# A four-stage network on eight cores: the first attention unit split by pairs of heads and reordered, and the coupling matrix split beside GRU steps

### What is the reference?

```python
# x: (64, 32, 256), cond: (64, 256)
def L0(x):                                    # 16 heads of 128, modulated by cond
    x1 = ln(x) * (1.0 + scale1) + shift1      # ada = cond @ ada_w + ada_b
    q, k, v = split(x1 @ qkv_w + qkv_b)
    attn = softmax(einsum('bthd,bshd->bhts', q, k) * DH ** -0.5)
    attn_out = einsum('bhts,bshd->bthd', attn, v).reshape(...) @ out_w + out_b
    x = x + gate1 * attn_out
    x2 = ln(x) * (1.0 + scale2) + shift2
    return x + gate2 * (gelu(x2 @ ffn_w1 + ffn_b1) @ ffn_w2 + ffn_b2)
def L1(x): ...                                # GRU cell over 32 steps
def L2(x): ...                                # block keys, softmax over 8 blocks, layernorm
def L3(x):                                    # RK4 over 32 steps, four products each
    i_couple = tanh(q) @ coupling.T
    dq = q - q ** 3 / 3.0 - p + drive + i_couple + bias
    ...
x = x + L0(x); x = x + L1(x); x = x + L2(x); x = x + L3(x)
```

### What was edited?

In the first unit the query and key weights are split in two parts: the columns of heads 0 and 1 first, then those of heads 2 and 3, on ScalarE (`early_hi`) and VectorE (`early_lo`, `first_low`). ScalarE evicts the first query ahead of the first unit's value weights, and makes all high parts of the second unit's weights behind the first unit's last query; the high part of the value weights of chunk 1 comes behind the copy of the second half of V, which moves from VectorE to ScalarE for this unit. VectorE makes the low part of the second unit's key weights of chunk 1 (`second_k`, from GpSimd) and that of its value weights of chunk 0 one key later; the softmaxes of units 0 and 1 are normalised ahead of the next unit's first key, and their transposes are split around keys. The query and key projections of a unit's first head wait for their own weights each. GpSimd splits the second unit of output weights in the third unit, and the coupling matrix in eight pieces of 64 columns beside GRU steps 0, 1, 2, 4 and 11 to 14, where it did so in one piece ahead of the FFN's weights. Left out of the diff is only the declaration of three semaphores.

```diff
@@ -66,6 +66,7 @@
 ADA_ORDER = (SCALE1, SHIFT1, GATE1, SCALE2, SHIFT2, GATE2)
 
 
+TWO_HEADS = (slice(0, 2 * DH), slice(2 * DH, HU * DH))
 SOFT = ("max", "sub", "sum", "recip", "norm", "tr0", "tr1", "tr2", "tr3")
 GRU_PE = ("r", "hn", "z")
 GRU_ACT = ("r", "i_n", "z", "n", "zc")
@@ -108,6 +109,8 @@
 HALF = TOK // 2
 
 TAIL = (14, 6)
+
+J_STEPS = (0, 1, 2, 4, 11, 12, 13, 14)
 
 CHUNK = 512
 
@@ -393,6 +396,8 @@
                         if u == 2:
 
                             sp.wait_ge(*((first_k, 1) if kc else (first_v, 1)))
+                        if u == 3 and kc:
+                            sp.wait_ge(second_k, 1)
                     sp.dma_start(flat(raw[:, s, kc, :, :]), qkv_w[u, :, kc, :]).then_inc(ld_w[s][kc], 16)
 
             def load_wo(u):
@@ -465,13 +470,16 @@
 
             def project_qk(u, h):
                 s, n = u % 2, HU * u + h
-                if h == 0 and u:
-                    pe.wait_ge(wlo0, 3 * u + 1)
-                    pe.wait_ge(wlo1, 3 * u - 1)
+                if h == 2 and not u:
+                    pe.wait_ge(wlo0, 2)
+                    pe.wait_ge(first_q, 1)
+                    pe.wait_ge(first_k, 1)
                 hs_ = slice(h * DH, h * DH + DH)
                 for t, (banks, ev, v_ev) in enumerate(((QB, q_ev, va_ev), (KB, k_ev, vd_ev))):
 
                     if h == 0 and u:
+                        pe.wait_ge(wlo0, 3 * u + t)
+                        pe.wait_ge(*((second_k, 1) if u == 1 and t else (wlo1, 3 * u - 2 + t)))
                         pe.wait_ge(v_ev, u)
                     elif n >= 2:
                         pe.wait_ge(ev, n - 1)
@@ -483,20 +491,18 @@
 
                 hs_ = slice(0, DH)
                 pe.wait_ge(xhi, 2 * KC)
-                halves = ((QB, 1, first_q), (KB, 2, first_k))
-                for t, (banks, kc0, kc1) in enumerate(halves):
+                for t, banks in enumerate((QB, KB)):
                     to = ps[:, banks[0], 0:TOK]
-                    pe.wait_ge(whi0, t + 1)
-                    pe.wait_ge(first_hi, t + 1)
+                    pe.wait_ge(early_hi, KC * (t + 1))
                     for c in range(KC):
                         pe.matmul(to, W_hi[:, 0, c, t, hs_], x_hi[:, c, :], start=c == 0, stop=False)
                     for c in range(KC):
                         pe.wait_ge(xlo, 2 * c + 2)
                         pe.matmul(to, W_hi[:, 0, c, t, hs_], x_lo[:, c, :], start=False, stop=False)
-                for t, (banks, kc0, kc1) in enumerate(halves):
+                for t, banks in enumerate((QB, KB)):
                     to = ps[:, banks[0], 0:TOK]
                     for c in range(KC):
-                        pe.wait_ge(*((kc1, 1) if c else (wlo0, kc0)))
+                        pe.wait_ge(early_lo, KC * t + c + 1)
                         r = pe.matmul(to, W_lo[:, 0, c, t, hs_], x_hi[:, c, :], start=False, stop=c == KC - 1)
                     r.then_inc(qk_mm, 1)
 
@@ -922,7 +928,7 @@
             pe.matmul(variances(1), ones[:, :], yt2[:, PARTS[1], 0, :], start=True, stop=True).then_inc(l_pe, 1)
 
 
-            pe.wait_ge(jsp, 2)
+            pe.wait_ge(jsp, 2 * len(J_STEPS))
             for t in range(T):
                 for k in (1, 2, 3, 4):
                     def product(bank, c, kk, part, w_, first=False, last=False, many=1):
@@ -1023,20 +1029,25 @@
             act.wait_ge(consts, 1)
             norm(1)
             for third in range(3):
+                if third == 2:
+                    query(0, 0)
                 act.wait_ge(ld_first[third], 16)
-                act.activation(W_hi[:, 0, 0, third, :], raw[:, 0, 0, third, :], ACT.Copy).then_inc(whi0, 1)
-                act.activation(W_hi[:, 0, 1, third, :], raw[:, 0, 1, third, :], ACT.Copy).then_inc(first_hi, 1)
+                if third < 2:
+                    for c in range(KC):
+                        act.activation(W_hi[:, 0, c, third, TWO_HEADS[0]], raw[:, 0, c, third, TWO_HEADS[0]], ACT.Copy).then_inc(early_hi, 1)
+                own = TWO_HEADS[1] if third < 2 else slice(0, HU * DH)
+                for c in range(KC):
+                    act.activation(W_hi[:, 0, c, third, own], raw[:, 0, c, third, own], ACT.Copy).then_inc(first_hi if c else whi0, 1)
                 if third == 0:
                     for c in range(KC):
                         for i in range(2):
                             high(c, i, (mod_pool, 5 + i) if c else (modn, 5 + i))
             for u in range(NU):
                 for h in range(3):
-                    query(u, h)
+                    if u or h:
+                        query(u, h)
                     if u == 0:
-                        if h:
-                            weights_high(1, h - 1)
-                            weights_high1(1, h - 1)
+                        continue
                     elif u + 1 < NU:
                         weights_high(u + 1, h)
                         weights_high1(u + 1, h)
@@ -1059,14 +1070,20 @@
                     out_high(u - 1, 0)
                 query(u, 3)
                 if u == 0:
-                    weights_high(1, 2)
-                    weights_high1(1, 2)
+                    for third in range(3):
+                        weights_high(1, third)
+                    for third in range(2):
+                        weights_high1(1, third)
                 if u:
                     out_high(u - 1, 1)
                 value(u)
                 if u:
                     out_high(u - 1, 2)
                 exp(u)
+                if u == 0:
+                    act.wait_ge(v_mm, 2)
+                    act.activation(V[:, 0, 1, :], ps[:, VB[1], :], ACT.Copy).then_inc(vd_ev, 1)
+                    weights_high1(1, 2)
                 if u:
                     out_high(u - 1, 3)
             for h in range(HU):
@@ -1319,26 +1336,46 @@
             for i in range(2):
                 dve.wait_ge(modn, 3 + i)
                 modulate(0, i, SHIFT1, Ad)
-            weights_low(0, 0)
+            def first_low(third, c, part, made, count, done):
+
+                own = TWO_HEADS[part]
+                dve.wait_ge(made, count)
+                TT(W_lo[:, 0, c, third, own], raw[:, 0, c, third, own], W_hi[:, 0, c, third, own], Su).then_inc(done, 1)
+
+            for c in range(KC):
+                first_low(0, c, 0, early_hi, c + 1, early_lo)
             for c in range(KC):
                 for i in range(2):
                     low(2 * c + i + 1, c, i)
-            dve.wait_ge(first_hi, 1)
-            TT(W_lo[:, 0, 1, 0, :], raw[:, 0, 1, 0, :], W_hi[:, 0, 1, 0, :], Su).then_inc(first_q, 1)
-            weights_low(0, 1)
-            dve.wait_ge(first_hi, 2)
-            TT(W_lo[:, 0, 1, 1, :], raw[:, 0, 1, 1, :], W_hi[:, 0, 1, 1, :], Su).then_inc(first_k, 1)
+            for c in range(KC):
+                first_low(1, c, 0, early_hi, KC + c + 1, early_lo)
+            for third, last in enumerate((first_q, first_k)):
+                first_low(third, 0, 1, whi0, third + 1, wlo0)
+                first_low(third, 1, 1, first_hi, third + 1, last)
 
             for u in range(NU):
                 if u:
                     soft_sum(u - 1)
+                if u == 1:
+                    soft_norm(0)
+                    soft_turn(0, range(2))
+                if u == 2:
+                    soft_norm(1)
                 key(u, 0)
-                if u:
+                if u == 1:
+                    soft_turn(0, range(2, BT))
+                elif u == 2:
+                    ada_add(ADA_UNIT[u])
+                    soft_turn(u - 1, range(2))
+                elif u:
                     soft_norm(u - 1)
-                    if u in ADA_UNIT:
-                        ada_add(ADA_UNIT[u])
+                    ada_add(ADA_UNIT[u])
                 key(u, 1)
-                if u:
+                if u == 1:
+                    weights_low(1, 2)
+                elif u == 2:
+                    soft_turn(u - 1, range(2, BT))
+                elif u:
                     soft_turn(u - 1, range(BT))
                 key(u, 2)
                 if u == NU - 1:
@@ -1361,11 +1398,14 @@
                 if u:
                     out_low(u - 1, 1)
                 soft_a(u)
+                if u == 0:
+                    dve.wait_ge(whi1, 2)
+                    TT(W_lo[:, 1, 1, 1, :], raw[:, 1, 1, 1, :], W_hi[:, 1, 1, 1, :], Su).then_inc(second_k, 1)
                 if u:
                     out_low(u - 1, 2)
-                value(u)
-                weights_low(u + 1, 2)
                 if u:
+                    value(u)
+                    weights_low(u + 1, 2)
                     out_low(u - 1, 3)
             for h in range(HU):
                 out_low(NU - 1, h)
@@ -1739,18 +1779,14 @@
                         pool.wait_ge(hi_, n)
                         TT(W_lo[:, 0, kc, third, :], raw[:, 0, kc, third, :], W_hi[:, 0, kc, third, :], Su).then_inc(done, 1)
                     continue
-                for third in range(3):
```

(23 more changed lines are left out.)

### What did one profiled run look like?

One profiled execution on the slowest core, in us unless ns is written; L12 is line 12 of the kernel. 1 busy time (PEld: TensorE's weight loads), 2 busy tenths in 40 slices (PEclk: granted clock), 3 DMA queues, 4 the chain that ended last, 5 costly groups with the idle time before them and its releaser, 6 DMA issues.

```text
span 283.5 us, 13464 instructions; the slowest of 8 cores (282.4 to 283.5 us)
## 1 busy us (share of the span) xinstructions
PE 269.4 (95%) x5355; PEld 224.2 (79%) x5355; DVE 225.7 (80%) x1355; ACT 119.5 (42%) x561; POOL 143.5 (51%) x390
## 2 busy tenths in 40 slices
PE   8879999999999999999998899999999999999996
PEld 8756687878888988899997677878778787787775
DVE  4847758667777666655556999999999999999996
ACT  3558445445287354334344524333332333323221
POOL 3639929999443246455531254544443444343342
DMA  6996999230000000000000000000000000000000
GB/s 132 302 321 219 268 297 344 99 112 2 0 3 0 5 3 2 6 2 5 5 6 2 2 3 2 3 13 4 3 5 5 13 2 3 5 13 3 6 2 13
DMA packets 5439, 15.86 MB, mean 56 GB/s; under 512 B 1024, under 2 KB 1664, under 8 KB 5248
## 3 DMA queue, kind: packets, MB, share of 16 engines
q1 hardware_dynamic: 4816, 14.42, 16.2%
q10 hardware_dynamic: 560, 0.58, 1.0%
HBM read 14.74 MB, written 0.26 MB: 53 GB/s over the span
## 4 chain that ended last, share of the span: by engine, by line
PE 44%; DVE 42%; DMA 6%; issue 4%; ACT 2%; SPq 1%; DVEq 0%
PE ps L447 14%; PE ps L773 8%; DVE ps L1595 6%; PE ps L570 6%; DMA raw<-qkv_w 5%; DVE ps L1600 4%; DVE cubed L1609 4%; DVE th_h L1589 4%; PE ps L930 4%; DVE cubic L1605 3%; PE ps L546 3%; PE ps L782 2%; DVE s_p L1651 1%; DVE s_p L1639 1%; DVE Pp L1665 1%
## 5 line engine op out<-in xcount | busy, mean ns | idle before, releaser
L570 PE MATMUL ps<-idle 128*128 128x128 bf16 x1016 | 86.0, 218 | 0.4 <-DVE s_bp L1545 0.2
L930 PEld LDWEIGHTS ps<-th_h,J_h 128*128 128x128 f16 x2048 | 61.9, 96 | 26.9 <-ACT th_h L1192 26.0
L930 PE MATMUL ps<-th_h,J_h 128*128 128x48 f16 (+1 forms) x2048 | 73.7, 176 | 4.7 <-ACT th_h L1192 0.6
L570 PEld LDWEIGHTS ps<-idle 128*128 128x128 bf16 x1016 | 58.6, 96 | 1.2 <-DVE s_bp L1545 0.4
L1192 ACT ACTIVATE th_h<-ps 128x16 f16<-128x16 f32 x127 | 23.3, 183 | 81.2 <-DVE ps L1595 81.2
L1609 DVE TENSOR_TENSOR_SCAN cubed<-cubic 128x64 f32<-128x64 f32 x128 | 36.6, 286 | 0.0
L1858 POOL TENSOR_TENSOR V__149<-Pp,Kt 128x64 f32<-128x64 f32 x32 | 10.2, 318 | 48.7 <-DVE Pp L1665 48.7
L773 PE MATMUL ps<-hp,hh_b 128*128 128x32 f16 (+2 forms) x768 | 31.8, 176 | 1.1 <-DVE hp L1495 0.4
L773 PEld LDWEIGHTS ps<-hp,hh_b 128*128 128x128 f16 x768 | 25.6, 96 | 4.3 <-DVE hp L1495 2.8
L1595 DVE SCALAR_TENSOR_TENSOR ps<-ps,cubed 128x16 f32<-128x16 f32 x127 | 23.5, 185 | 1.3 <-PE ps L930 0.2
L1600 DVE SCALAR_TENSOR_TENSOR ps<-ps,cubed 128x16 f32<-128x16 f32 x127 | 23.4, 185 | 0.1
(11 more groups left out here) (270 smaller groups left out, 648.6 us busy)
## 6 DMA issues: line engine op xcount, KB each, us to landing
raw<-qkv_w SPq DMA_DIRECT2D x6, 768.0 KB, 9.2
raw_wo<-out_w SPq DMA_DIRECT2D x4, 512.0 KB, 13.3
raw<-qkv_w SPq DMA_DIRECT2D x3, 512.0 KB, 7.8
f_raw<-ffn_w SPq DMA_DIRECT2D x2, 512.0 KB, 15.3
f_raw<-ffn_w SPq DMA_DIRECT2D x1, 1024.0 KB, 14.2
ada_sb<-ada_w SPq DMA_DIRECT2D x1, 768.0 KB, 11.9
hh<-w_hh SPq DMA_DIRECT2D x1, 768.0 KB, 12.7
ih_raw<-w_ih SPq DMA_DIRECT2D x1, 768.0 KB, 4.8
```

The lines of the kernel that those rows point to most:

```text
L570: pe.matmul(ps[:, bank, 512 - P:512], idle[:, :], idle[:, :], start=False, stop=False, skip_group_check=True)
L930: return pe.matmul(copies(bank, c * B, many), J_h[:, w_, kk, c * P:c * P + P], repeated(th_h[:, k % 2, part, kk * B:kk * B + B], many), st ...
```

### What were the times without the change?

| what | value |
|---|---|
| time, median of 3 | 285.42 us (285.38 to 285.67) |
| time of the profiled execution | 285.28 us |
| its span, slowest core | 283.5 us (cores 282.4 to 283.5) |
| busy: PE, DVE, POOL, ACT | 95%, 80%, 51%, 42% |
| attention's TensorE work in the span | about 12 to 74 us |
| granted clock, median of each die | 1.000 and 1.000 |

### Faster or slower?

The edit hardly moved the run time (+0.3%).

The changed kernel takes 286.31 us (median of 18 runs, 285.02 to 287.60) and the kernel before, in the same rounds, 285.52 us (285.10 to 286.47): a ratio of 1.003 (95% interval 1.0016 to 1.0044). It is slower, where 283.8 us was forecast. (Device times are some 1.9 us above the longest span. Medians are over all runs, while ratios and their intervals leave out the few runs in which a die was disturbed, and a ratio isn't exactly the quotient of the two medians.)

A forecast was written before the change was run, and what follows sets the result against it. Attention was taken as bound by TensorE's work plus its waits: 3.0 us removed, 1.2 us of new waits, 0.2 us lost in the GRU, net 1.6 us, from 285.4 to 283.8 us (282.7 to 284.9).

The forecast's parts named there:

- the coupling matrix's copy: GpSimd queue ahead of the FFN: taking the 1.9 us copy out gives nothing, since the queue has slack.
- The waits that were to go: TensorE's waits in attention, 26 to 74 us: 1.5 + 0.8 + 0.4 + 0.3 = 3.0 us removed.
- the 1.5 us at the third head's scores: Attention, TensorE's largest wait: goes, as the second unit's weights ScalarE sat behind come after the last query; 1.5 us.
- the 0.8 us for the softmax's transposes: Attention, two TensorE waits, 0.8 us together: shrink to nothing, with normalising and half the transposes ahead of the first key.
- the 0.4 us for V's eviction: Attention, wait for V's eviction, 0.41 us: attacked by the change, counted as 0.4 us removed.
- the 1.2 us of new waits: Second unit: TensorE stands 0.9 us at its first projection and 0.3 us at its key; 1.2 us set against the gain.
- forecast net of 1.8: Attention: 3.0 us of waits removed less 1.2 us of new waits, 1.8 us gained.
- The 0.3 us for the split by pairs of heads: Start of attention: the pair-wise split attacks the smaller stops of the first projection, some 0.3 us.
- The GRU term: GRU steps: of eight 0.37 us coupling pieces on GpSimd perhaps two hit VectorE's chain, 0.2 us lost.
- The strongest way to the other side: Second unit waits 2.5 us instead of 1.2 and GpSimd's pieces hit all eight GRU steps for 1 us: 285.9 us.

### Why was the prediction wrong?

**The main cause.** The forecast was 283.8 us; the changed kernel took 286.31 us against 285.52 us before. On two of eight cores of the profiled run GpSimd's last split of the GRU input weights now ran beside VectorE's addition of the attention result to the residual. The two additions took 1.61 instead of 0.48 us, TensorE stood 1.14 us for them, its granted clock then fell to 0.50 for some 3 us, and the way from attention to the first GRU step took 23.1 instead of 21.3 us (25.0 us on one core of another run). The time is that of the slowest core, so one late core is enough. The profiled run itself (285.71 us) is one of the nine milder ones of 18; the other nine took 286.68 us or more, and the traces on record hold none of them. The one trace of the changed kernel at such a time is of a run on another chip (288.26 us): its slowest core, 286.3 us, collides, and its clock stays low from 78 to 84.9 us, into the FFN's products. With only that split moved to where VectorE has gaps the same kernel took 285.44 us, ratio 0.9978 to the kernel before (interval up to 0.9996), and no run above 286.20 us, where the unmoved one had 1.0061 on the same chip; and the kernel before with only the collision put in took 288.23 instead of 285.65 us (four runs). Such a block of one engine by the other is what the Trainium skill tells in SBUF — State Buffer, section "Who interferes with whom": a VectorE instruction with two SBUF inputs contends with a GpSimd instruction that reads SBUF, and the second to issue blocks until the first ends. Both operations here are of those kinds, and the trace agrees: the addition ended just after GpSimd's (75.26 and 75.11 us).

**The step that failed.** The prediction said that the coupling matrix's copy leaves a GpSimd queue "that has slack before the FFN, so it gives nothing", and put that term at nothing. It looked at GpSimd only as something that others wait for. Nobody waited for that split; what counts is what it runs beside. Before, it ended 0.8 to 0.9 us ahead of the additions on every one of eight cores, which is a margin and not slack. The change moved both sides: attention ends 0.9 to 1.9 us earlier on seven cores, and the split, with 3.1 us of work less ahead of it, ends earlier on four cores and later on four. It is later because the load of the fourth unit's weights waits for the low part of the second unit's value weights, which the change makes later: the issue went from 26.25 to 28.61 us on core 4. With that part made early the issue came at 22.7 to 23.5 us and GpSimd ended before 72 us on all cores. The prediction didn't follow that wait at all.

**The waits that were to go** went in the profiled run: on core 4, on which the sum was made, the 1.5 us at the third head's scores, the 0.8 us for the softmax's transposes and the 0.4 us for V's eviction are gone, and the 1.2 us of new waits that the sum set against them did not appear. Attention ends 1.5 us earlier there, and on four other cores at 72.2 instead of 73.8 us, 1.6 us for the forecast net of 1.8. This mechanism was right, but the 1.5 us was the size of one core: on the others that wait had been at most 1.0 us, and the gain followed it. Cores 2, 5 and 7 had waited 0.9, under 0.2 and 1.0 us, and 0.8 us each for the transposes, and gained 1.8, 1.0 and 1.9 us. That a net of 1.8 us met a gain of 1.6 us is in part chance, since both the sum's wait and its new waits were too large for most cores.

**The 0.3 us for the split by pairs of heads** was a term without a basis: with the split undone attention ended at 72.2 to 72.9 us on cores 0 to 3, and with it at 72.4 to 73.2 us on the same cores of the same chip (in the changed kernel with only GpSimd's last split put behind the residual) and at 72.0 to 72.9 us on six cores of the change.

**The median core is not the slowest.** The sum was made on one core. In the kernel before, the waits now removed seem to have taken up what a core lost at its start: core 0 had the lower clock at 11 to 15 us and yet ended attention with the others, at 73.7 us; it waited 0.2 us for the third query, where core 4, without a fall of the clock, waited 1.5 us. In the changed kernel the loss passes through. On core 1 TensorE stood for `x_hi`, here from its timeline with ScalarE's copies that it waited for:

```profile
11.00 0.72 ACT L1037 ACTIVATE W_hi<-raw 128x256 f16<-128x256 f32 x2 [3.33 <-DMA raw<-qkv_w]
...
12.24 0.89 ACT L980 ACTIVATE x_hi<-xc 128x128 f16<-128x128 f32 x4
...
12.59 0.56 PE L571 MATMUL ps<-idle 128*128 128x128 bf16 x7 [1.83 <-ACT x_hi L980]
```

and the lower clock followed at 14 to 17 us; its attention ended at 74.1 us, 2 us behind the best. The wait at the third head's scores also came back on single cores: 0.6 to 0.9 us on three cores of the changed kernel in the trace from the other chip, and up to 1.9 us on a core of the same kernel with the last split beside the FFN. So even with the collision away (the last split where VectorE has gaps) the median core gained 1.4 us (282.1 against 283.5 us) and the slowest only 0.4 us (283.6 against 284.0 us). What makes the input's first weights land late on a core was not tried.

**The GRU term** (0.2 us for GpSimd's pieces meeting VectorE's chain) was 0.3 us: 53.7 against 53.4 us. Its working isn't borne out: on core 4 VectorE's multiplication took 0.30 us or more in four GRU steps, where it did so in three before, and only two of the four start beside a coupling piece. The strongest way to the other side named 285.9 us, but by longer waits in the second unit and hits in all eight steps; neither happened, so its nearness to 286.3 us is chance.

### What carries over to other kernels?

When a change moves an engine's timing, list what the work that nobody waits for will run beside, on the slowest and on the fastest core: here 0.9 us of distance between GpSimd's last split and VectorE's residual decided the sign of the outcome against the waits of attention. When an operation that frees a buffer is moved back in its engine's order, follow the load that waits for it to the last engine that the load feeds. And a gain of 1.6 us on the median core is worth only what the slowest core keeps of it, when the removed waits were also the room in which late cores caught up.

### What did the runs show of the hardware that was not expected?

- A stop of TensorE of 1.1 to 1.2 us was followed by about 3.4 us at the lower clock (75.6 to 79.0 us on core 4 of the change) on six of eight cores in the kernel made to collide, and on two cores it was not. The fall came anywhere between 75 and 78.3 us. The Trainium skill, TensorE: Matmul & The Clock Gate, section "Terms", puts the penalty at the throttled time times one half, which would be an estimate of about 1.7 us for 3.4 us; here it cost 0.8 us. That VectorE and ScalarE set the pace in part of that stretch would fit, and wasn't tried.
- Where it lay, each time 1.8 to 2.0 us of GpSimd's split cost VectorE over 1 us or TensorE nearly that: beside the residual 1.61 for 0.48 us, beside the layer norm 2.19 for 0.89 us, and beside the FFN 0.9 us of TensorE's wait for VectorE's differences. Only where VectorE had gaps did it cost nothing.
- The part behind the last GRU scan took 134.5 us before, 134.2 us in the change and 134.8 us with the start undone, within 0.3 us on each core and with the same operations. The cause is open.
- On one of the chips the cores 4 to 7 show a granted clock of 0.81 from 26 us or earlier to 31 us or later, in the profiles of all four kernels tried there; the kernel before has median spans of 284.3 to 284.5 us on them there and 282.7 to 283.0 us on cores 0 to 3.
